# Feed-forward: GpSimd's sums and scalings as two operations over 256 columns each

**Profiler page.** The page is one execution under the profiler, slowest core; times in us unless marked ns, Lnnn a source line. Parts: engine busy times, 40 slices in busy tenths (PEclk is TensorE's granted clock), DMA queues, the critical chain, the costliest instruction groups (busy, mean ns, idle before and its releaser), DMA issues.

```text
span 2647.3 us, 43293 instructions
## 1 busy us (share of the span) xinstructions
PE 2262.6 (85%) x14708; PEld 1161.1 (44%) x14917; DVE 1506.6 (57%) x2392; ACT 1075.0 (41%) x1677; POOL 1277.4 (48%) x1085
## 2 busy tenths in 40 slices
PE   8799975667676689999996699999999999999990
PEld 5477752233332345555553344444444444444440
DVE  4599976888888467777788522232323322332226
ACT  2379847988897445555553111111111111111110
POOL 0366744777778523555567640150733603361205
PEclk9799987888888789999998899999999999999995
DMA  6400013443338424455464553353644634454537
GB/s 247 151 2 2 2 54 142 189 186 150 131 131 344 152 49 90 106 117 111 106 146 136 151 129 73 76 150 68 159 112 121 165 69 107 119 150 119 123 68 278
DMA packets 475070, 329.64 MB, mean 125 GB/s; under 512 B 382362, under 2 KB 385434, under 8 KB 474426
## 3 DMA queue, kind: packets, MB, share of 16 engines
q1 hardware_dynamic: 451898, 248.15, 34.7%
q0 software_dynamic: 23040, 79.72, 9.4%
HBM read 101.77 MB, written 136.64 MB: 90 GB/s over the span
## 4 chain that ended last, share of the span: by engine, by line
PE 52%; DVE 6%; issue 3%; ACT 2%; POOL 2%; DMA 1%; SPq 0%; POOLq 0%; ACTq 0%; DVEq 0%
PE e_gate_up L2309 27%; PE e_out L2322 14%; PE a_out L1142 5%; PE a_ring L1096 4%; DVE weights L1345 1%; DVE a_run L1445 1%; PE a_ring L1052 1%; DVE a_top L1352 1%; DVE a_total L1365 0%; ACT a_xn L1194 0%; DMA e_mid_t<-sorted_y,plan_y_rows 0%; PE a_ring L1130 0%; ACT weights L1222 0%; POOL e_mid_t L2249 0%; PE a_scores L1113 0%
## 5 line engine op out<-in xcount | busy, mean ns | idle before, releaser
L2309 PE MATMUL e_gate_up<-weights,keys 128*128 x3337 | 745.0, 380 | 16.8 <-DMA keys<-sorted_x 13.1
L2373 DVE TENSOR_TENSOR e_mid<-e_gate,e_gate_up 128x512 f32<-128x512 f32 x142 | 97.6, 687 | 757.5 <-ACT e_gate L2348 757.5
L2309 PEld LDWEIGHTS e_gate_up<-weights,keys 128*128 128x128 bf16 x3408 | 334.0, 98 | 416.1 <-issue 15.4
L2322 PE MATMUL e_out<-weights,e_mid_t 128*128 x1668 | 377.5, 379 | 4.7 <-DMA e_mid_t<-e_mid_parts 1.8
L2348 ACT ACTIVATE e_gate<-e_gate_up 128x512 f32<-128x512 f32 x142 | 84.8, 597 | 639.6 <-PE e_gate_up L2309 639.6
L2322 PEld LDWEIGHTS e_out<-weights,e_mid_t 128*128 128x128 bf16 x1704 | 166.7, 98 | 204.2 <-issue 3.7
L1675 POOL TENSOR_TENSOR f_y<-f_y,f_side 128x512 f32<-128x512 f32 x128 | 186.3, 1456 | 126.5 <-DVE f_y L1952 126.5
L2207 POOL TENSOR_TENSOR e_token<-e_token 1x1 f32<-1x1 f32 x6 | 1.1, 183 | 505.5 <-PE e_out L2322 505.5
L1738 PE MATMUL f_product<-f_xq_t,weights 128*128 128x512 bf16 x490 | 152.5, 441 | 59.9 <-DVE f_padded L1947 54.1
L2214 POOL TENSOR_TENSOR weights<-raw_weights,weights 128x1024 bf16<-128x1024 f32 x88 | 188.5, 2142 | 7.4
L1096 PE MATMUL a_ring<-weights 128*128 128x512 bf16 x752 | 173.9, 388 | 12.1 <-DVE weights L1337 9.1
(11 more groups left out here) (311 smaller groups left out, 3999.6 us busy)
## 6 DMA issues: line engine op xcount, KB each, us to landing
sorted_x<-f_zero_row SPq DMA_DIRECT2D x8, 8448.0 KB, 23.8
raw_weights<-in_w POOLq DMA_DIRECT2D x88, 512.0 KB, 4.3
sorted_y<-f_zero_row SPq DMA_DIRECT2D x1, 18176.0 KB, 68.9
sorted_y<-e_y_rows SPq DMA_DIRECT2D x71, 256.0 KB, 2.2
x<-in_x SPq DMA_DIRECT2D x4, 2048.0 KB, 19.9
out<-x SPq DMA_DIRECT2D x32, 256.0 KB, 5.1
weights<-in_w_t SPq DMA_DIRECT2D x1, 4096.0 KB, 16.8
f_second_hidden<-in_w_t SPq DMA_DIRECT2D x1, 4096.0 KB, 13.8
```

Of the source, the lines that this page charges most:

```text
L2309: last = nc.tensor.matmul(gate_up[half][:, part, :], x_t[:, u, a, k, :], plan.weights13[:, bass.ds(expert % 2, 1), b, k, col:col + 512], s ...
L2322: last = nc.tensor.matmul(out[:, :], mid_t[:, u, j // (MC // 2), a, j % (MC // 2), :], plan.weights2[:, bass.ds(expert % 2, 1), b, j, :], ...
L2373: nc.vector.tensor_tensor(mid[:, half, :], gate[:, half, :], gate_up[half][:, 1, :], ALU.mult).then_inc(mid_made, 1)
```

**Old kernel.**

| what | value |
|---|---|
| profiled execution's own time | 2649.48 us |
| span of the profile | 2647.3 us |
| feed-forward, 470 to 820 us: busy ScalarE / VectorE / GpSimd / TensorE | 315.3 / 300.9 / 273.3 / 238.7 us of 350 |
| GpSimd sums (L1675), 128 of 128x512 | 186.3 us, mean 1456 ns |
| GpSimd scalings (L1681), 64 + 64 of 128x512 | 92.1 and 94.9 us, mean 1451 and 1487 ns |
| VectorE left tap (L1952), 128 of 128x512 | 136.5 us, mean 1066 ns |
| VectorE row of scales, each x8: L1980, L1982 (both 128x4), L1983 (128x512) | mean 555, 890, 1332 ns |
| VectorE operations to set beside them: L1981 (128x4, one), L1934 (128x512, mean) | 180, 420 ns |

**Reference program.**

```python
def _L0_ffn_ref(x, w1, conv_w, conv_b, w2):
    h = bit_linear(x, w1)                      # rows rounded to 8 bits, weights ternary; 512 -> 2048
    h = depthwise_conv1d(h.transpose(0, 2, 1), conv_w, conv_b)   # 3 taps along the 512 rows
    h = h.transpose(0, 2, 1)
    h = jax.nn.silu(h)
    return bit_linear(h, w2)                   # 2048 -> 512
...
x = x + _L0_ffn_ref(_layernorm(x, axis=-1), L0_ffn_w1, L0_ffn_conv_w, L0_ffn_conv_b, L0_ffn_w2)
```

**Change tried.** Each of the two GpSimd operations of a step becomes two, over columns 0 to 255 and 256 to 511, each of which raises the semaphore by one. ScalarE, the only reader of these semaphores, waits for twice the counts.

```diff
                 if step < N:
                     pool.wait_ge(left_added, step + 1)
-                    nc.gpsimd.tensor_tensor(y[:, step % BUF, :], y[:, step % BUF, :], side[:, step % BUF, :], ALU.add
-                                            ).then_inc(right_added, 1)
+                    for half in (slice(0, S // 2), slice(S // 2, S)):
+                        nc.gpsimd.tensor_tensor(y[:, step % BUF, half], y[:, step % BUF, half],
+                                                side[:, step % BUF, half], ALU.add).then_inc(right_added, 1)
                 n = step - UP_LAG
                 if 0 <= n < N:
                     if n % HC == 0:
                         pool.wait_ge(row2_copied, n // HC + 1)
-                    nc.gpsimd.tensor_tensor(chunk(n), chunk(n), up2_row[:, :], ALU.mult).then_inc(scaled_up, 1)
+                    for half in (slice(0, S // 2), slice(S // 2, S)):
+                        nc.gpsimd.tensor_tensor(chunk(n)[:, half], chunk(n)[:, half], up2_row[:, half], ALU.mult
+                                                ).then_inc(scaled_up, 1)
...
-                act.wait_ge(right_added, n + 1)
+                act.wait_ge(right_added, 2 * n + 2)
...
-                act.wait_ge(scaled_up, n + 1)
+                act.wait_ge(scaled_up, 2 * n + 2)
...
-                at_least(act, scaled_up, HC * b)
+                at_least(act, scaled_up, 2 * HC * b)
```

**After the run.** Run time stayed within half a per cent, up by 0.41%.

With both operations cut, the kernel took 2659.70 us (median of 7 executions, 2654.03 to 2665.15), and the kernel before 2651.01 us beside it. The ratio is 1.0041 with a 95% interval of 1.0027 to 1.0056, some 11 us slower. The forecast was 2641 us, faster.

What follows compares the result with a forecast made beforehand. The prediction took a chain between VectorE, GpSimd and ScalarE, not one engine's total, to bound the feed-forward step. Terms: +8 us GpSimd work, -8 us tap, -8 us row of scales, sum -8 us, so 2641 us, range 2622 to 2668.

Steps and rivals of the forecast that it cites:

- Work added to GpSimd: 44 us: In the feed-forward, cutting 256 GpSimd operations in two was to add about 172 ns each, 44 us of GpSimd work.
- The step without a gap: Where GpSimd runs gapless in the feed-forward, its step was to grow from about 2.95 to 3.3 us, about ScalarE's pace.
- A fifth of the 44 us: Share of GpSimd's added feed-forward work charged to the kernel's time, most fitting in idle time: +8 us.
- the strongest way to the other side: In gapless feed-forward stretches SiLU waits for GpSimd, about half the 44 us shows, VectorE's gain lands idle: 2670 us; slower 0.33.
- VectorE's waits halve: Halved GpSimd operations halve VectorE's waits: 21 of 42 us at the tap, half of about 2 us per batch at the scales.
- 16 us of VectorE's gain reach the end: Of VectorE's shorter waits, 8 us at the feed-forward's tap and 8 us at the row of scales were to shorten the kernel.

**Why the prediction was wrong.**

The prediction credited 16 us to VectorE's shorter waits and charged 8 us for GpSimd's extra work. The charge was far too small: the sum's half of that work alone cost 15.1 us. And the time that ScalarE no longer waited for VectorE it waited for GpSimd instead.

**The main cause.** The change is two changes of opposite sign. With only the scaling cut in two, the kernel was 0.21% faster (interval 0.07 to 0.35%), and the feed-forward took 476.1 us against 483.3 before. Cutting the sum as well took it to 491.2 us: 15.1 us more, which eat the gain and make the loss of 0.41%. What costs is one more GpSimd operation in each step, wherever it stands and whether or not anyone waits for it. A one-column sum of 0.2 us that nobody waits for, added to the kernel with only the scaling cut, made it as slow as the change, behind the sum (0.37% slower than before) and ahead of it (0.42%). Between back-to-back operations a whole sum took 1.24 us from start to start, two halves took 1.37 us. The traces show it, of the kernel before and of the kernel after:

```profile
684.10 1.27 POOL L1675 TENSOR_TENSOR f_y<-f_y,f_side 128x512 f32<-128x512 f32 x1
...
685.34 1.29 POOL L1681 TENSOR_TENSOR f_second_hidden<-f_second_hidden,f_up_row 128x512 f32<-128x512 f32 x1
```

```profile
686.45 1.42 POOL L1676 TENSOR_TENSOR f_y<-f_y,f_side 128x256 f32<-128x256 f32 x2
...
687.82 1.44 POOL L1683 TENSOR_TENSOR f_second_hidden<-f_second_hidden,f_up_row 128x256 f32<-128x256 f32 x2
```

128 times 0.13 us are 17 us, and 15.1 us were measured: once the scalings are cut, GpSimd is on its way to setting the pace (last step below), and an operation's fixed time on it shows nearly in full. The run with everything in four says the same, 60.9 us for 512 further operations, 0.12 us each.

**Step by step.**

- *Work added to GpSimd: 44 us.* Close. Its sums and scalings grew by 58.0 us. The shortest whole operations took 1257 and 1282 ns, the shortest halves 712 and 725 ns, which makes about 43 us; the rest is that more of the smaller operations are held up (128 of them by more than 0.15 us beyond the shortest, 77 before). The step without a gap came out as forecast too: 2.95 to 3.3 us there, 2.99 to 3.32 us in the mean here.
- *"A fifth of the 44 us" shows.* This is the step that failed. For all 256 extra operations it charged 8 us; the sum's 128 alone cost 15.1 us, nearly their whole fixed time. It rested on GpSimd's 75.6 us of waiting for the tap in 380 us, taken as room, and on 6.6 us of SiLU's waiting for the sum, which is the total of seven waits and only part of it. GpSimd's idle time lies in a few places: 126.5 us in 66 waits over the whole feed-forward, against 80.6 us in 29 waits after the change, and some 45 us of either lie in the first 16 steps. From the third batch to the seventh it waited at seven steps of each batch before, 10.5 to 13.1 us in all, and after the change at one, in one batch at two, for 4.8 or 4.9 us. Between them GpSimd runs without a gap, and there a longer step delays the next SiLU. ScalarE's SiLU waited 16.3 us for the sum before and 36.8 us after. The prediction had named this as the strongest way to the other side, with 2670 us: GpSimd becomes the engine that SiLU waits for, and VectorE's gain lands in idle time. That is what happened, at a smaller size: 2659.7 us.
- *VectorE's waits halve.* Right for the row of scales: its three operations took 555 + 890 + 1332 = 2777 ns per batch before and 560 + 429 + 850 = 1839 ns after, 0.94 us saved where 1 us was forecast. Wrong for the tap: 21 us forecast, (1066 - 1011) x 128 = 7 us measured. The longest tap fell from 1.85 to 1.33 us, but the median rose from 0.97 to 1.09 us: a busier GpSimd meets more taps, each for a shorter time.
- *16 us of VectorE's gain reach the end.* They do not. With only the scaling cut 7.2 us did, net of its own extra operations; in the whole change ScalarE waited 20.8 us less for VectorE, and its SiLU 20.5 us more for GpSimd. The pace had moved. Followed back from the last SiLU to the first, each operation to what released it or to the one before it on its engine, GpSimd's operations make up 19 of 442 us before, 138 of 435 with only the scaling cut and 234 of 450 in the change, VectorE's 195, 133 and 88. Relief for VectorE no longer counted where GpSimd had become the engine that the others followed.

The Trainium skill, "SBUF — State Buffer", section "Who interferes with whom", says that a VectorE instruction with two inputs in SBUF and a GpSimd instruction that reads SBUF contend for ports that are held by one of the two alone. The traces agree: a tap begun 0.01 us before a whole GpSimd sum took 1.83 us instead of 0.73, and with halves no tap took more than 1.33 us. A wait can also go on past the operation in which it began, as the last section shows.

**What stays open.** Two one-column operations per step, with sum and scaling whole, cost only 0.12% (0.00 to 0.24%), although GpSimd was then as busy as after the change (428 against 425 us in the feed-forward). They shorten VectorE's waits as the cut scaling does, and the run does not separate the two effects. With only the sum cut the kernel was 0.14% slower (0.01 to 0.28%), and there GpSimd was no more the engine that set the pace than before (22 of 450 us, followed back as above); the tap, 1138 ns instead of 1066, took 9.2 us more in all. Why it grew was not tried. TensorE's mean granted clock over the feed-forward was 0.84 of full speed before and with only the scaling cut, 0.82 with only the sum cut and 0.81 in the change. VectorE's waits for TensorE's two products were as long in the change as before (74.5 and 74.6 us), so nothing here shows that the clock made the loss, but that too was not tried. And where GpSimd's extra operation stands may matter a little: by the last SiLU, the one-column operation had cost 2.4 us less behind the sum than ahead of it, in one execution of each.

**What to carry to other kernels.**

When two engines hold each other up by whole operations, cut one operation at a time and measure the cuts apart, since they can have opposite signs: here the first cut gained 0.21%, and the second on top of it lost 0.62%. Which one to cut was not told by who waits for it. With either cut alone SiLU waited about 25 us for the sum; the difference was that ScalarE's wait for VectorE's product fell from 27.6 to 9.0 us with the scaling cut and only to 24.2 us with the sum cut. An engine that is idle a quarter of the time is no room for fixed costs if its idle time lies in a few places: count the waits and look at the stretches between them. And follow a wait that a change removes to the engine that waits next.

**What was not expected of the hardware.**

A VectorE operation can wait through many GpSimd operations, not only the one that is running. At the end of the feed-forward in the kernel after, a 128x4 operation that takes 0.23 us elsewhere took 13.45 us:

```profile
873.58 22.41 POOL L1683 TENSOR_TENSOR f_second_hidden<-f_second_hidden,f_up_row 128x256 f32<-128x256 f32 x32 [0.77 <-ACT f_up_row L1871]
...
882.57 13.45 DVE L1992 TENSOR_SCALAR f_down<-f_top,f_mean 128x4 f32<-128x4 f32 x1
```

It ended at 896.02 us, as the 32 gapless halves ended at 895.99. In the kernel before it took 0.96 us at the same place, beside whole operations. Here it cost about half a microsecond: TensorE's last product ended at 897.91 us and VectorE's next sums began at 898.45. With the scaling cut and a one-column operation behind the sum, an operation of the batch's maximum took 7.32 us in the same way, until 14 gapless halves ended, and the last row of scales came later for it; that kernel lost 4.0 us after its last SiLU. With the one-column operation ahead of the sum, the 128x4 operation took 13.06 us and ended at 894.41 us, as the last gapless half ended at 894.39. In most other places VectorE got in after the operation that was running, and what decides between the two was not tried.
